# Graph attention with residual and layernorm: the adjacency turn in two pieces, and another order at both ends

**Trace summary.** The page is one execution under the profiler, slowest core; times in us unless marked ns, Lnnn a source line. Parts: engine busy times, 40 slices in busy tenths (PEclk is TensorE's granted clock), DMA queues, the critical chain, the costliest instruction groups (busy, mean ns, idle before and its releaser), DMA issues.

```text
span 2499.9 us, 57510 instructions
## 1 busy us (share of the span) xinstructions
PE 2444.0 (98%) x23910; PEld 962.3 (38%) x23910; DVE 2174.7 (87%) x2396; ACT 2177.5 (87%) x2602; POOL 2232.8 (89%) x1064
## 2 busy tenths in 40 slices
PE   8979999999999999999999999999999999999996
PEld 6843333333333333333333333333333333333332
DVE  3369999988998889898999889898999889998996
ACT  2259999999999998999899999989899999999995
POOL 2049999999999999999999999999999999999994
PEclk9989999999999999999999999999999999999998
DMA  6333434444453344443435343543535343433431
GB/s 144 134 77 28 35 27 35 60 34 44 33 79 30 32 44 43 69 35 35 43 43 68 27 48 31 80 32 27 51 44 69 27 43 36 50 28 31 48 35 43
DMA packets 149732, 120.22 MB, mean 48 GB/s; under 512 B 5344, under 2 KB 137696, under 8 KB 149472
## 3 DMA queue, kind: packets, MB, share of 16 engines
q0 software_dynamic: 139776, 83.90, 37.6%
q1 hardware_dynamic: 9696, 32.64, 3.9%
HBM read 300.94 MB, written 16.91 MB: 127 GB/s over the span
## 4 chain that ended last, share of the span: by engine, by line
PE 88%; DVE 6%; ACT 3%; issue 2%; DMA 1%; POOL 0%; SPq 0%; DVEq 0%; ACTq 0%; POOLq 0%
PE psum L872 64%; PE psum L905 8%; PE psum L797 5%; DVE e L710 5%; PE psum L888 4%; ACT mask L432 2%; PE psum L827 2%; PE psum L833 2%; PE psum L912 1%; PE psum L930 1%; PE psum L804 1%; DMA z<-y_rows 0%; DVE stats L688 0%; DMA r<-in_L_gnn_weight_v 0%; ACT adjT L381 0%
## 5 line engine op out<-in xcount | busy, mean ns | idle before, releaser
L710 DVE SCALAR_TENSOR_TENSOR e<-r,q,psum 128x1024 f32<-128x1024 f32 (+1 forms) x1920 | 2046.5, 1134 | 211.3 <-ACT adjT L381 207.1
L432 ACT ACTIVATE mask<-e,negq 128x1024 uint8<-128x1024 f32 x1792 | 1908.8, 1145 | 162.4 <-PE psum L912 125.5
L872 PE MATMUL psum<-e,W 128*32 128x512 f32 x16384 | 1868.0, 594 | 10.3 <-POOL e L340 3.9
L330 POOL TENSOR_SCALAR e<-r,q 128x1024 f32<-128x1024 f32 x384 | 1097.9, 2859 | 71.5 <-PE psum L888 60.6
L340 POOL TENSOR_TENSOR e<-e,adjT 128x1024 f32<-128x1024 f32 x384 | 927.8, 2416 | 27.4 <-ACT adjT L381 3.7
L872 PEld LDWEIGHTS psum<-e,W 128*32 128x32 f32 x16384 | 552.4, 110 | 1004.7 <-issue 821.9
L905 PE MATMUL psum<-mask,wM 128*8 128x512 bf16 (+1 forms) x3584 | 314.1, 379 | 2.2 <-DVE wA L614 2.2
L905 PEld LDWEIGHTS psum<-mask,wM 128*8 128x8 bf16 (+1 forms) x3584 | 114.2, 88 | 311.4 <-issue 233.2
L293 POOL DMA_DIRECT2D adj<-in_adj x256 | 200.1, 782 | 9.6 <-PE psum L797 6.3
L381 ACT COPY adjT<-psum 128x512 f32<-128x512 f32 x256 | 140.0, 588 | 20.4 <-PE psum L797 19.0
L912 PE MATMUL psum<-adjT,wA 128*30 128x512 fp8e4 x1024 | 155.5, 393 | 0.0
(11 more groups left out here) (94 smaller groups left out, 454.0 us busy)
## 6 DMA issues: line engine op xcount, KB each, us to landing
adj<-in_adj POOLq DMA_DIRECT2D x256, 256.0 KB, 7.0
r<-r_rows SPq DMA_DIRECT2D x7, 2048.0 KB, 10.7
e<-in_x SPq DMA_DIRECT2D x16, 512.0 KB, 3.6
y_rows<-e POOLq DMA_DIRECT2D x16, 512.0 KB, 2.9
z<-y_rows POOLq DMA_DIRECT2D x16, 512.0 KB, 10.0
out<-z SPq DMA_DIRECT2D x16, 512.0 KB, 2.6
z<-in_L_gnn_weight SPq DMA_DIRECT2D x1, 256.0 KB, 3.8
sumT<-in_L_gnn_proj_w SPq DMA_DIRECT2D x1, 256.0 KB, 7.4
```

What stands on the lines that cost most here:

```text
L330: nc.gpsimd.tensor_scalar(e[:, e_slot(S, LAST), :], r[:, c % 2, LAST, :], q[:, s, LAST:H], None, ALU.max).then_inc(max_ready, 1)
L432: nc.scalar.activation(mask[:, S % 2 * H + h, :, 1], e[:, e_slot(S, h), :], ACT.Sign, bias=negq[:, s, h:h + 1]).then_inc(mask_ready, 1)
L710: return nc.vector.scalar_tensor_tensor(e[:, e_slot(c * MT + s, h), n0:n1], r[:, c % 2, h, n0:n1], q[:, s, h:h + 1], words[:, n0:n1, s % I ...
L872: ins = nc.tensor.matmul(psum[t * DT:(t + 1) * DT, h, :], W[:, s, h, k * DT:(k + 1) * DT], e[:, e_slot(S, h), a * HB:(a + 1) * HB], start= ...
```

**Timings so far.**

- median of 3 executions: 2498.85 us (2498.23 to 2500.43)
- profiled execution: 2501.68 us, span 2499.9 us
- busy: PE / DVE / ACT / POOL: 2444.0 / 2174.7 / 2177.5 / 2232.8 us
- chain that ended last, by engine: PE 88%, DVE 6%, ACT 3%
- first product of S on PE: 15.41 us
- last Y added by DVE; PE's transposes of r begin: 144.62 us; 147.93 us
- waits of PE at the turn of adj for DVE: 3.2 us in all, 8 times
- last chunk: scaling of the sums; first normalisation: 2480.37 us; 2494.19 us

**Task.**

```python
support = (x @ weight).reshape(-1, H, D).transpose(1, 0, 2)         # S
f1 = einsum('hnd,hd->hn', support, weight_u)[:, None, :]
f2 = einsum('hnd,hd->hn', support, weight_v)[:, :, None]
masked = leaky_relu(f1 + f2, 0.2) * adj
mask = masked != 0
m = max(where(mask, masked, -inf), axis=2);  m = where(isfinite(m), m, 0)
e = where(mask, exp(masked - m), 0)
attn = e / e.sum(axis=2)                                            # 0 where the sum is 0
out = einsum('hnm,hmd->hnd', attn, support) -> [N, H*D]
out = out + bias + x @ proj_w.T + proj_b
return layernorm(x + out)
```

**Change tried.** TensorE's turn of adj for the next group is cut in two: unit a = 0 is transposed before the mask sums of the third tile, unit a = 1 after them. For the last four x tiles all four S products come first and then the four Y products; VectorE takes these last Y values in among the steps that lead to r. For the last chunk Y is loaded into a free part of r by a plain DMA and added by VectorE, where an accumulating DMA into z was; VectorE takes statistics of each half right after it, and ScalarE normalises the second half while VectorE normalises the first. At the start the weights are loaded before x, and VectorE's four memsets come behind PT and the bias. rstd is also written to PSUM, for the operation that makes nmr.

```diff
@@ sync
-            sp.dma_start(x_in[:, 0, :, :], x_v[0]).then_inc(x_loaded[0], 16)
             sp.dma_start(Bs[:, :, 0:F], weight...).then_inc(B_loaded, 16)
             sp.dma_start(uv[:, 0, :], weight_u...).then_inc(B_loaded, 16)
             sp.dma_start(uv[:, 1, :], weight_v...).then_inc(B_loaded, 16)
+            sp.dma_start(x_in[:, 0, :, :], x_v[0]).then_inc(x_loaded[0], 16)
...
+            sp.wait_ge(e_ready, (CH - 1) * GC * (I * H - NP))
+            sp.wait_ge(e_ready_last, (CH - 1) * GC * NP)
+            for b in range(2):
+                sp.wait_ge(y_stored[b], 16 * NG // 2)
+            for a in range(2):
+                sp.dma_start(Yl[:, a, :, :], y_in_v[CH - 1, a]).then_inc(y_last[a], 16)
             store_out(CH - 2)
-            store_out(CH - 1)
+            sp.wait_ge(out_ready, (CH - 1) * 2 + 1)
+            sp.dma_start(out_v[CH - 1, 0], z[:, 0, :, :]).then_inc(out_stored, 16)
+            sp.wait_ge(out_ready_act, 1)
+            sp.dma_start(out_v[CH - 1, 1], z[:, 1, :, :]).then_inc(out_stored, 16)
@@ gpsimd
-            for a in range(2):
-                add_Y(CH - 1, a)
@@ scalar
             deviation(CH - 1)
+            normalise(CH - 1, 1)
@@ vector
-            (four memsets of wM, wM2, wA, w0: now behind the PT and b_row lines)
...
+            for t in range(MT - XG):
+                take_Y(t)
             dve.wait_ge(S_out, 2 * MT)
             nc.vector.tensor_reduce(mx[:, :], f_all[:, 0:H, :], AX.X, ALU.max).then_inc(f1_max, 1)
...
+            for t in range(MT - XG, MT - 2):
+                take_Y(t)
             dve.wait_ge(r_ready, H)
             nc.vector.tensor_scalar(r_nat, r_nat, R_MAX, None, ALU.min).then_inc(r_bounded, 1)
+            for t in range(MT - 2, MT):
+                take_Y(t)
...
@@ attend_half (last chunk)
-                ins.then_inc(turn_taken, H // 2)
+                link(ins)
+                dve.wait_ge(y_last[a], 16)
+                nc.vector.tensor_tensor(z[:, a, :, :], z[:, a, :, :], Yl[:, a, :, :], ALU.add).then_inc(y_sum[a], 1)
@@ behind the loop
             for a in range(2):
                 attend_half(CH - 1, a)
-            for k in range(2 * J):
-                row_stats(CH - 1, k)
+                for k in range(a * J, (a + 1) * J):
+                    row_stats(CH - 1, k)
             for k in range(2 * J):
                 mean_and_variance(CH - 1, k)
             rstd_part(CH - 1)
-            for k in range(2 * J):
+            shift(CH - 1)
+            for k in range(J):
                 normalise(CH - 1, k)
@@ tensor
-            def turn_adj(G):
+            def turn_adj(G, halves):
-                for a in range(2):
+                for a in halves:
...
-                for j in range(XG):
+                for j, is_S in [(j, w) for w in (1, 0) for j in range(XG)] if g == NG - 1 else [(j, w) for j in range(XG) for w in (1, 0)]:
...
+                    if s % I == 2:
+                        turn_adj((c * MT + s) // I + 1, (0,))
                     if s:
                         mask_sums(c, s - 1)
                     if s % I == 2:
-                        turn_adj((c * MT + s) // I + 1)
+                        turn_adj((c * MT + s) // I + 1, (1,))
```

More of the change, by code:

```diff
@@ L125, in build @@
         r_T = r1[:, 1536:1536 + H * MT].rearrange("p (k n) -> p k n", n=P)
+        Yl = r[:, CH % 2, 0:2, :].rearrange("p h n -> p (h n)").rearrange("p (a j f) -> p a j f", a=2, f=F)
         sum_flat = sumT[:, :, :].rearrange("p b n -> p (b n)")
@@ L152, in build @@
         pos = scratch[:, 320:352].rearrange("p (h m) -> p h m", h=H)
+        rstd_ps = scratch[:, 384:384 + 2 * J]
         C_ps = scratch[:, 0:MT * H].rearrange("p (t h) -> p t h", h=H)
@@ L174, in build @@
         y_stored = [sem(f"y_stored{b}") for b in range(2)]
+        y_last = [sem(f"y_last{a}") for a in range(2)]
+        y_sum = [sem(f"y_sum{a}") for a in range(2)]
+        out_ready_act = sem("out_ready_act")
         y_added = [sem(f"y_added{a}") for a in range(2)]
@@ L309, in add_Y @@
             def add_Y(c, a):
-                pool.wait_ge(turn_taken, c * ROUNDS + 1 + (H if c < CH - 1 else H // 2 * (a + 1)))
+                pool.wait_ge(turn_taken, c * ROUNDS + 1 + H)
                 pool.dma_start(z[:, a, :, :], y_in_v[c, a], accum_op=ALU.add).then_inc(y_added[a], 16)
@@ L485, in normalise @@
                                                scale=rstd[:, k:k + 1])
-                ins.then_inc(out_ready, 1)
+                ins.then_inc(out_ready if c < CH - 1 else out_ready_act, 1)
             def rest(c, s):
@@ L545, in _ @@
                         link(ins)
[L547 to L550, removed]
             dve.wait_ge(pwT_ready, 1)
@@ L557, in _, with take_Y @@
             link(nc.vector.tensor_tensor(b_row[:, :], b_row[:, :], b2, ALU.add))
-            for t in range(MT):
+            nc.vector.memset(wM[:, :, :, 0:ER], 0.0)
+            nc.vector.memset(wM2[:, :, :, 0:M1], 0.0)
+            nc.vector.memset(wA[:, :, :], 0.0)
+            nc.vector.memset(w0[:, :], 0.0).then_inc(w0_ready, 1)
+            def take_Y(t):
                 g, j = t // XG, t % XG
@@ L683, in attend_half @@
                                                   rden[:, h, a * J:(a + 1) * J].unsqueeze(2).to_broadcast([P, J, D]), ALU.mult)
-                ins.then_inc(turn_taken, H // 2)
+                link(ins)
+                dve.wait_ge(y_last[a], 16)
+                nc.vector.tensor_tensor(z[:, a, :, :], z[:, a, :, :], Yl[:, a, :, :], ALU.add).then_inc(y_sum[a], 1)
             def row_stats(c, k):
-                dve.wait_ge(y_added[k // J], (c + 1) * 16)
+                if c < CH - 1:
+                    dve.wait_ge(y_added[k // J], (c + 1) * 16)
+                else:
+                    dve.wait_ge(y_sum[k // J], 1)
                 nc.vector.bn_stats(stats[:, k, :], z[:, k // J, k % J, :]).then_inc(stats_ready, 1)
@@ L695, in rstd_part @@
                 dve.wait_ge(std_ready, c + 1)
-                nc.vector.reciprocal(rstd[:, :], std[:, :]).then_inc(rstd_ready, 1)
+                nc.vector.reciprocal(rstd[:, :], std[:, :])
+                nc.vector.reciprocal(rstd_ps, std[:, :]).then_inc(rstd_ready, 1)
             def shift(c):
                 dve.wait_ge(rstd_ready, c + 1)
-                nc.vector.scalar_tensor_tensor(nmr[:, :], mv[:, :, 0], -1.0, rstd[:, :], ALU.mult, ALU.mult).then_inc(nmr_ready, 1)
+                nc.vector.scalar_tensor_tensor(nmr[:, :], mv[:, :, 0], -1.0, rstd_ps, ALU.mult, ALU.mult).then_inc(nmr_ready, 1)
             def normalise(c, k):
@@ L821, in _ @@
                 pe.wait_ge(xT_sb, g + 1)
-                for j in range(XG):
+                for j, is_S in [(j, w) for w in (1, 0) for j in range(XG)] if g == NG - 1 else [(j, w) for j in range(XG) for w in (1, 0)]:
                     t = g * XG + j
[L824 to L829, removed]
+                    if is_S:
+                        if t >= 2:
+                            pe.wait_ge(S_out, (t - 1) * 2)
+                        for k in range(KT):
+                            ins = nc.tensor.matmul(psum[:, j % 2, 0:F + 2 * H], xT[:, g % 2, k, j * P:(j + 1) * P],
+                                                   Bs[:, k, :], start=(k == 0), stop=(k == KT - 1))
+                        ins.then_inc(S_psum, 1)
+                        continue
                     if t >= 2:
@@ L836, in _ @@
                     if t == 10:
-                        turn_adj(0)
+                        turn_adj(0, (0, 1))
                     if j == 0 and g + 1 < NG:
```

**Effect.** New time over old: 1.0064, so slower.

The changed kernel takes 2514.99 us (2513.33 to 2515.71, 6 runs) against 2498.54 us (2497.56 to 2500.43, 6 runs) before: ratio 1.0064, 95% interval 1.0052 to 1.0077, so 16.4 us slower. Its profiled execution has a span of 2513.8 us.

What follows compares the result with a forecast made beforehand. The prediction took TensorE to set the pace, busy 2444.0 of 2499.9 us. From 2499 it took 9 for the ends, added 38 for the cut turn and took 10 for recovered stalls: about 2518 us, range 2485 to 2532.

Steps and rivals of the forecast that it cites:

- The sign: Whole kernel: the change was predicted to make it slower, chance 0.67, against 0.28 for faster and 0.05 for same.
- the main cause: TensorE's turn of adj, cut in two: the switch to full-width transposes and back paid twice per group, 127 x 0.30 = 38 us.
- The rival, a wait for VectorE: Experiments' rival, no chance given: the first half, ahead of the mask sums, waits for VectorE's reads of the last words.
- The gain at the two ends: Before and behind the loop: three parts on TensorE's path at the ends save together about 9 us.
- Memsets behind PT, weights ahead of x: Start of the kernel: the copy of PT no longer waits for four memsets, saving about 2 us.
- Y added by VectorE and half the normalisation on ScalarE in the last chunk: Behind the loop: two additions replace the accumulating DMA and ScalarE normalises one half beside VectorE, saving about 5 us.
- S of the last four tiles first: Before the loop: the maximum and exponentials run under four Y products, where TensorE stood, saving about 2.4 us.
- The 10 us given back: Inside the loop: the earlier first half of the turn recovers TensorE's waits and stalls, entered as 10 us less.
- hidden stalls: Inside the loop's products: stalls whose recovery may add 5 to 10 us, beside 3.2 us of TensorE waiting for VectorE.
- the forecast's other side: In the loop: switching between column groups and full width costs nothing behind numerators, giving about 2486 us; chance of faster 0.28.

**Why the range held, and which steps behind it were wrong.**

The kernel is slower because TensorE, with the turn of adj cut in two, passes once more per group from 32-column products to full-width transposes and back: 0.256 us each time, 32.5 us over 127 groups. The rest of the change takes back 17.6 us, most of it through one operand that was moved to PSUM. The forecast was 2518 us, made of 2499 - 9 + 38 - 10; measured were 2515.0 us. The sign and the main cause were right. Of the three terms one was a little too large, one nearly twice too large, and one was filled by a gain that the forecast did not know of. The runs give about 2499 - 5 + 33 - 13 in their place. That the sum came within 3 us is luck.

**The main cause: right, and the price 4.5 to 6 us too high.** The forecast said that cutting the turn of adj in two makes TensorE pass twice per group from 32-column products to full-width transposes and back, at 0.30 us more each time, 38 us over 127 groups. With the cut alone in the kernel before, the time rose from 2499.1 to 2531.1 us, by 32.0 us; taking the cut alone out of the changed kernel lowered it from 2515.0 to 2481.5 us, by 33.5 us. That is 0.25 to 0.26 us per group. In the chain of waits the two halves of the turn take 1.20 us where the whole took 1.02, and the mask sums and adjacency products between them 0.55 instead of 0.46 us: 0.18 + 0.09 = 0.27 us more in the group shown. Over the groups with no change in TensorE's idle time the median is 0.256 us more, and 127 x 0.256 = 32.5 us. The forecast had added the 0.14 us by which the next numerators are longer (3.57 against 3.43 us); that is paid once per group with or without the cut, and the return that was actually added, to the mask sums, cost 0.09 us. It had also put the transposes 0.107 us apart where they start 0.109 us apart, so the transposes' part of the price is 1.02 - 0.87 = 0.15 us per passage and not 0.16. The Trainium skill, "TensorEngine Tiling (Array Packing)", section Key Properties, says that changing the tiling mode, not just the tile, drains TensorE. The time beside the transposes' body, 0.15 us in each piece of four and of two, agrees with it.

**The rival, a wait for VectorE: refuted as the cause of the loss.** With the whole turn ahead of the mask sums, both halves as early as the first is in the change, the kernel took 2495.1 us, 19.9 us less than the change, with about the same waits of TensorE at its transposes (5.4 against 5.8 us). A turn in three pieces, with one more passage and fewer waits (3.1 us in all), raised the time from 2515.0 to 2570.5 us. Standing early does bring some waits: with the rest of the change in, TensorE waited for VectorE at the transposes 5.8 us with the cut and not at all with the whole turn behind the mask sums. But the 0.256 us come from the groups without any new wait, and over 127 groups they already make the loss.

**The gain at the two ends: 9 us forecast, about 5 us measured.** Everything of the change but the cut gained 17.6 us, and 12.8 of them came with another part (next point), which leaves 4.9 us, known to a microsecond or two. The steps one by one:

- Memsets behind PT, weights ahead of x: 2 us forecast; the first product of S came 2.4 us earlier.
- Y added by VectorE and half the normalisation on ScalarE in the last chunk: 5 us forecast; 3.1 to 4.5 us in the traces (from the first transpose behind the loop to the end, 23.8 to 25.2 us in three kernels with the old end, 20.7 with the new one). The additions took 1.23 us for the 1.1 us of the estimate.
- S of the last four tiles first: 2.4 us forecast, nothing measured. With the turn of adj whole, the kernel took 2482.0 us without it and 2481.5 with it, a difference within the spread of the runs. The forecast read the 3.3 us in which TensorE stood as time that VectorE, GpSimd and ScalarE needed, and took their chain to slide forward whole. But GpSimd's all-reduce of the maximum began only at 141.60 us, 5.6 us after the instruction that calls for its code, while its input lay ready from 139.14. That the code and nothing else held it is read from the trace; no run called for it earlier. And the last two Y products now wait for VectorE to take the two before them (2.9 us). The Trainium skill, "GPSIMD Engine Reference", section 2.1 Instruction dispatch, puts the load of a kernel's code before its first call at about 6 us, with no instruction visible; the trace's 5.6 us agree.

**The 10 us given back: near in size by luck, wrong in origin.** The forecast expected 5 to 10 us back from hidden stalls, because the earlier first half lets VectorE go on sooner. The cut gave back nothing that the runs show: 32.0 and 33.5 us lost, where the passages alone make 32.5. The time came from a line that the forecast did not price at all, rstd written to PSUM as well, for the operation that makes nmr. Before, that operation on 8 columns, with both tensors in SBUF, held VectorE 1.82 to 2.95 us in each of seven chunks, 18.0 us in all. With that one operand in PSUM it takes 0.16 us, and this edit alone brought the kernel before from 2499.5 to 2486.7 us. In the traces the sixteen tiles around it went from 72.88 to 71.42 us in most chunks, 1.46 of the 2.4 us that VectorE saved. In all seven chunks of the kernel before, the operation ended 0.03 to 0.04 us behind the end of a GpSimd product (685.33 and 685.29 us in the first). The Trainium skill, "SBUF — State Buffer", section Terms, says of the port pair that VectorE and GpSimd share: "Lock-allocated, exclusive, held for the full instruction — the loser **fully blocks**". The trace agrees in the ends. That the operation is no longer held once one operand lies in PSUM is shown by the run; that GpSimd's hold on the ports is the reason rests on the seven ends and the page, as no run left GpSimd's products out.

The row was in reach: a look at nmr by itself in the trace of the kernel before shows a median of 2.66 us for 8 columns. And the forecast's other side, a switch that costs nothing, is 2480 to 2485 us by its own terms (2499 - 9 and 5 to 10 less), not 2486.

**What to carry to other kernels.**

Count the passages between column groups and full width in TensorE's stream, and keep full-width transposes together: here each piece cost 0.15 us beside its body, its return about 0.1 us more, and 127 extra pieces outweighed every gain. The same change without the cut takes 2481.5 us; with it, 2515.0. Look for small VectorE operations whose duration has nothing to do with their size; here both tensors in SBUF beside a busy GpSimd meant 2.6 us for 8 columns, and a second reciprocal into PSUM (0.16 us) brought it down to 0.16 us. A change made of several edits should be priced edit by edit, the helper lines too.

**What was not expected of the hardware.**

- Cutting the turn a second time, between the mask products and the two adjacency products, cost 0.44 us per group where the first cut cost 0.26. The adjacency products took 0.02 to 0.06 us in the chain directly behind the mask products, with which they ran side by side, and 0.33 us with two transposes in front.
- A group's time on TensorE rose by 0.22 to 0.30 us wherever the turn was cut in two, but TensorE's idle time before the transposes hardly moved (4.2 to 5.9 us from the kernel before to the change): the price stands in the spacing of instructions that count as busy.
- The slow nmr lost TensorE about 1.5 us per chunk, over 10 us in all, although TensorE's recorded waits for VectorE's e summed to about 4 us before. A late e shows in the profile as a longer run of 32 numerator products and not as idle time. Around the last nmr, the timeline of the kernel before and that of the same kernel with rstd in PSUM:

```profile
2419.53 4.10 PE L872 MATMUL psum<-e,W 128*32 128x512 f32 x32
2423.88 4.19 PE L872 MATMUL psum<-e,W 128*32 128x512 f32 x32
...
2406.83 3.62 PE L874 MATMUL psum<-e,W 128*32 128x512 f32 x32
2410.69 3.64 PE L874 MATMUL psum<-e,W 128*32 128x512 f32 x32
```
